# First router spread over the self attention's end and the first mixture; third stage's scales by aggregate and power

**Profile.** One profiled execution on the slowest core, in us unless ns is written; L12 is line 12 of the kernel. 1 busy time (PEld: TensorE's weight loads), 2 busy tenths in 40 slices (PEclk: granted clock), 3 DMA queues, 4 the chain that ended last, 5 costly groups with the idle time before them and its releaser, 6 DMA issues.

```text
span 551.0 us, 10850 instructions
## 1 busy us (share of the span) xinstructions
PE 477.9 (87%) x3702; PEld 360.9 (66%) x3702; DVE 383.5 (70%) x983; ACT 268.9 (49%) x502; POOL 288.8 (52%) x437
## 2 busy tenths in 40 slices
PE   3877879999998447999989998999799989898896
PEld 2765647676776346777767776768576766686674
DVE  5254458888886644785865678777877787678763
ACT  2131247777776125555436533644464447433452
POOL 6945698898850121555543545344444454343453
PEclk9995669999999656999979998999999999898999
DMA  7500000401010000200000000000000000000000
GB/s 164 176 4 0 2 1 3 107 4 51 3 51 3 2 0 0 49 0 2 1 1 0 2 0 2 1 0 0 0 0 1 1 1 1 21 0 20 1 19 20
DMA packets 19336, 9.80 MB, mean 18 GB/s; under 512 B 6519, under 2 KB 18776, under 8 KB 19288
## 3 DMA queue, kind: packets, MB, share of 16 engines
q1 hardware_dynamic: 17848, 8.84, 5.9%
q10 hardware_dynamic: 1440, 0.33, 0.3%
HBM read 8.12 MB, written 1.05 MB: 17 GB/s over the span
## 4 chain that ended last, share of the span: by engine, by line
PE 63%; DVE 19%; issue 7%; POOL 4%; ACT 4%; DMA 1%; ACTq 0%; DVEq 0%; POOLq 0%
PE PS L1608 10%; PE PS L1610 9%; PE PS L1609 9%; PE PS L1481 4%; DVE work L1164 3%; PE PS L1470 3%; PE PS L1475 3%; PE PS L1443 2%; PE PS L1515 2%; PE PS L1656 2%; PE PS L1458 2%; PE PS L1572 2%; DVE t_b L855 1%; DVE work L1169 1%; DMA w_nat<-in_L_xattn_Wq_dram 1%
## 5 line engine op out<-in xcount | busy, mean ns | idle before, releaser
L556 POOL TENSOR_TENSOR HLO<-work,HHI 128x512 fp32r<-128x512 f32 x112 | 145.5, 1299 | 183.4 <-ACT HHI L744 181.9
L751 ACT ACTIVATE work<-PS 128x512 f32<-128x512 f32 x112 | 66.8, 596 | 99.6 <-PE PS L1610 95.5
L1164 DVE TENSOR_TENSOR work<-work,PS 128x512 f32<-128x512 f32 x104 | 71.0, 683 | 56.9 <-PE PS L1656 37.3
L744 ACT ACTIVATE HHI<-work 128x512 fp32r<-128x512 f32 x111 | 69.5, 626 | 47.8 <-DVE work L1169 47.7
L1169 DVE TENSOR_TENSOR work<-PS,work 128x512 f32<-128x512 f32 x112 | 77.1, 691 | 11.4 <-ACT work L751 3.1
L960 DVE TENSOR_REDUCE nmax<-PS 128x4 f32<-128x512 f32 x64 | 42.4, 683 | 9.3 <-PE PS L1443 9.1
L1656 PE MATMUL PS<-CWT,sel 128*128 128x512 bf16 (+1 forms) x68 | 27.3, 402 | 18.7 <-DVE work L1164 18.7
L646 ACT ACTIVATE EX<-PS 128x512 f32<-128x512 f32 x64 | 35.2, 606 | 13.4 <-PE PS L1458 13.4
L1608 PE MATMUL PS<-HHI,W0H_down 128*128 128x512 f32 x72 | 35.7, 495 | 0.0
L1608 PE MATMUL PS<-H2H,W0H_gate 128*128 128x512 f32 (+1 forms) x72 | 32.7, 454 | 2.2 <-issue 1.5
L1608 PE MATMUL PS<-H2H,W0H_up 128*128 128x512 f32 (+1 forms) x72 | 30.1, 419 | 2.9 <-DVE work L1169 2.9
(11 more groups left out here) (322 smaller groups left out, 1211.0 us busy)
## 6 DMA issues: line engine op xcount, KB each, us to landing
X<-in_x_dram SPq DMA_DIRECT2D x4, 256.0 KB, 6.7
raw<-in_L_ffn_e_gate_dram SPq DMA_DIRECT2D x1, 1024.0 KB, 5.4
raw<-in_L_ffn_e_up_dram SPq DMA_DIRECT2D x1, 1024.0 KB, 7.7
out_dram<-X SPq DMA_DIRECT2D x4, 256.0 KB, 2.3
ctx_nat<-in_ctx_dram SPq DMA_DIRECT2D x2, 308.0 KB
raw<-in_L_ffn_We_gate_dram SPq DMA_DIRECT2D x1, 512.0 KB, 3.9
raw<-in_L_ffn_We_up_dram SPq DMA_DIRECT2D x1, 512.0 KB, 3.9
raw<-in_L_ffn_We_down_dram SPq DMA_DIRECT2D x1, 512.0 KB, 4.1
```

The lines of the kernel that those rows point to most:

```text
L556: pool.tensor_tensor(HLO[t][:], HH[k % 2][:], HHI[t][:].bitcast(F32), ALU.subtract).then_inc(m_sem["lo"], 1)
L744: act.activation(HHI[turn_of(m, g, k)][:], HH[k % 2][:], ACT.Copy).then_inc(S["hi"], 1)
L751: act.activation(SG[c % 2][:], PS[:, c % 2, :], ACT.Silu).then_inc(S["silu"], 1)
L1164: dve.tensor_tensor(SG[c % 2][:], SG[c % 2][:], PS[:, 4, :], ALU.mult).then_inc(S["scaled"], 1)
```

**Timings so far.**

| what | value |
|---|---|
| time, median of 3 runs | 547.34 us (547.19 to 547.41) |
| the profiled execution's own time | 552.77 us |
| its span in the trace | 551.0 us |
| mean granted TensorE clock | 0.924 of full speed |
| TensorE busy | 477.9 us (87%) |
| VectorE busy | 383.5 us (70%) |
| ScalarE busy | 268.9 us (49%) |
| GpSimd busy | 288.8 us (52%) |
| chain that ended last, by engine | PE 63%, DVE 19%, issue 7%, POOL 4%, ACT 4% |

**Reference program.**

```python
x = x + tanh(g_xattn[0]) * strided_cross_attention(layernorm(x), ctx)   # 16 heads, 4 keys each
x = x + tanh(g_ffn[0])   * ffn0(layernorm(x))
x = x + tanh(g_xattn[1]) * context_query_attention(layernorm(x), ctx)
x = x + tanh(g_ffn[1])   * moe1(layernorm(x))                           # 16 experts of 64, 2 chosen, and a shared one

def ffn0(X):
    X = X + self_attention(rmsnorm(X, norm1_w))     # 16 heads of 8
    h2 = rmsnorm(X, norm2_w)
    probs = softmax(h2 @ router_w)                  # the first router: 8 experts
    topw, topi = top_k(probs, 2)
    topw = softmax(topw)
    combine = sum(one_hot(topi, 8) * topw[..., None], axis=1)
    shared = (silu(h2 @ sh_gate) * (h2 @ sh_up)) @ sh_down
    eout = (silu(h2 @ e_gate) * (h2 @ e_up)) @ e_down        # for each of 8 experts of 256
    return X + shared + sum_over_experts(eout * combine)
```

**Modification.** The first router works on the first group alone while the attention ends, and on the other three inside the first mixture's chunks of the first group. The softmax's exponentials are got from tanh, as (1 + t) / (1 - t). The scales of the later groups' tokens are worked out on GpSimd. In the third stage the moments come from `bn_aggr`, and the inverse root from GpSimd's power with one Newton step. The turning of the second mixture's weights uses one PSUM bank, not two in turn. Some buffers of the attention are allocated in another order.

```diff
-    TB, RB, LB = (5, 7), ((0, 7), (5, 5)), (1, 5)
+    TB, RB = 7, ((4, 5, 5, 5), (5, 5, 5, 5))
...
@@ GpSimd @@
+            def token_scales(lo, n):
+
+                at = slice(lo, lo + n)
+                st, a_, b_, c_ = stats[:, at, :], p_a[:, 0:n], p_b[:, 0:n], p_c[:, 0:n]
+                pool.wait_ge(b_sem["zs"], lo + n)
+                pool.tensor_tensor(a_, st[:, :, 1], st[:, :, 1], ALU.mult)
+                pool.tensor_tensor(b_, st[:, :, 4], st[:, :, 4], ALU.mult)
+                step(pool.tensor_tensor(c_, st[:, :, 2], st[:, :, 5], ALU.add))
+                pool.tensor_scalar(c_, c_, 1.0 / D, RMS_EPS, ALU.mult, ALU.add)
+                step(pool.tensor_tensor(a_, a_, b_, ALU.add))
+                step(pool.tensor_scalar(a_, a_, 0.5, None, ALU.mult))
+                step(pool.tensor_tensor(a_, a_, c_, ALU.add))
+                inverse_root(rstd[:, at], a_, b_)
+                pool.sem_inc(r_sem[0]["scale"], 1)
+
             def low_tokens(m, g):
 
                 pool.wait_ge(r_sem[m]["ht"], g * 2 + 3)
                 at = bass.ds(g * GT, GT)
                 pool.tensor_tensor(H2L[:, at], HT[m][side(m, g)][:], H2H[:, at].bitcast(F32), ALU.subtract).then_inc(r_sem[m]["low"], 1)
 
-            for g in range(G):
-                low_tokens(0, g)
+            token_scales(GB, 2 * GB)
+            low_tokens(0, 0)
+            token_scales(3 * GB, GB)
...
+                def root(i=g):
+                    pool.wait_ge(c_sem["mv"], i + 2)
+                    pool.tensor_tensor(less_mean, gmoments[:, :, 0], wide(few[:, 2:3]), ALU.mult)
+                    chained(i, 1, pool.tensor_tensor(v, gmoments[:, :, 1], wide(few[:, 0:1]), ALU.add))
+                    pool.tensor_tensor(h, v, wide(less_half[:]), ALU.mult)
+                    chained(i, 2, pool.tensor_tensor(y, v, wide(less_half[:]), ALU.pow))
+
+                def better_root(i=g):
+                    chained(i, 3, pool.tensor_tensor(t, y, y, ALU.mult))
+                    chained(i, 4, pool.tensor_tensor(t, t, h, ALU.mult))
+                    chained(i, 5, pool.tensor_tensor(t, t, wide(few[:, 1:2]), ALU.add))
+                    chained(i, 6, pool.tensor_tensor(y, y, t, ALU.mult))
+                    pool.tensor_tensor(gnmr[:], less_mean, y, ALU.mult).then_inc(c_sem["sc"], 1)
...
+                of_end = ((21, lambda: root(G)), (21, lambda: better_root(G))) if is_last(g) else ()
+                return by_chunk((2, lambda: context(0)), (4, lambda: context(2)), (5, root), (6, better_root), (8, lambda: bias(0)),
+                                (10, lambda: bias(2)), *of_end, (23 if is_last(g) else 27, lambda: low_tokens(1, g)))
+
+            mixtures(pool, chunks, by_chunk((2, lambda: low_tokens(0, 1)), (5, lambda: low_tokens(0, 2)), (8, lambda: low_tokens(0, 3))), matching)
...
@@ ScalarE: the functions with their order, the old router taken out @@
+            def tangents(p):
+                act.wait_ge(r_sem[0]["e1"], 2 * p + 2)
+                act.activation(PR[:, routed(p), :], PR[:, routed(p), :], ACT.Tanh, scale=0.5).then_inc(r_sem[0]["e1"], 1)
+
+            def tangent_of_two(p):
+                act.wait_ge(r_sem[0]["e2"], 2 * p + 2)
+                act.activation(wsel[:, routed(p), 1], wsel[:, routed(p), 1], ACT.Tanh, scale=0.5).then_inc(r_sem[0]["e2"], 1)
+
+            def turned_weights(k, bank, lo, n):
+                act.wait_ge(r_sem[0]["ct"], k + 2)
+                act.activation(CWT[:, lo * P:(lo + n) * P], PS[:, bank, 0:n * P // 2].bitcast(BF16), ACT.Copy).then_inc(r_sem[0]["ct_sb"], 1)
...
             def slot(of):
                 if of(0) is not None:
                     exp(of(0), 0)
                     exp(of(0), 1)
+                if of(1) == B - 1:
+                    tangents(0)
+                if of(0) == B - 1:
+                    tangent_of_two(0)
                 if of(4) is not None:
                     turned_input(of(4))
                 if of(2) is not None:
@@ -696,6 +779,8 @@
                     turned_queries_less_maximum(of(1))
                 if of(4) is not None:
                     high_keys(of(4))
+                if of(3) == B - 1:
+                    turned_tokens(0, 0)
...
-            R = r_sem[0]
-            act.wait_ge(halved, 2)
-            for g in range(G):
-                turned_tokens(0, g)
-            act.wait_ge(R["e1"], 2)
-            act.activation(PR[:], PR[:], ACT.Exp).then_inc(R["e1"], 1)
...
+            mixtures(act, chunks, by_chunk(*((c, turn(t)) for t, c in enumerate(TURN_AT)), (0, lambda: turned_weights(0, 4, 0, GB)),
+                                           (1, lambda: turned_tokens(0, 1)), (4, lambda: turned_tokens(0, 2)), (7, lambda: turned_tokens(0, 3)),
+                                           (10, lambda: tangents(1)), (12, lambda: tangent_of_two(1)),
+                                           (15, lambda: turned_weights(1, 5, GB, 2 * GB)), (16, lambda: turned_weights(2, 5, 3 * GB, GB))), matching)
...
@@ VectorE @@
+            def mean_squares():
+                ta, tb, st = t_a[:, 0:GB], t_b[:, 0:GB], stats[:, 0:GB, :]
+                dve.wait_ge(b_sem["zs"], GB)
+                dve.tensor_tensor(tb, st[:, :, 1], st[:, :, 1], ALU.mult)
+                lnc(dve.tensor_tensor(ta, st[:, :, 2], st[:, :, 5], ALU.add))
...
+            def better_root():
+                ta, tb = t_a[:, 0:GB], t_b[:, 0:GB]
+                lnc(dve.scalar_tensor_tensor(out=tb, in0=ROOT, scalar=-0.5, in1=ROOT, op0=ALU.mult, op1=ALU.mult))
+                lnc(dve.tensor_tensor(tb, tb, ta, ALU.mult))
+                lnc(dve.scalar_tensor_tensor(out=ROOT, in0=tb, scalar=1.5, in1=ROOT, op0=ALU.add, op1=ALU.mult))
+
+            def scaled_tokens(g):
+                if g >= 1:
+                    dve.wait_ge(R0["scale"], 3 if g == G - 1 else 2)
+                if g >= 2:
+                    dve.wait_ge(R0["t"], g)
+                for j in range(GB):
+                    b = g * GB + j
+                    ins = dve.tensor_scalar(HG[0][g % 2][:, j, :], Z[:, b, :], rstd[:, b:b + 1], None, ALU.mult)
+                ins.then_inc(R0["h"], 1)
+
+            C0 = Chain(r_chain[0], 18)
+
+            def logits_of_group(g):
+                at = slice(g * GB, (g + 1) * GB)
+                dve.wait_ge(R0["lg"], g + 2)
+                dve.tensor_copy(LG[:, at, 0:E0], PS[:, RB[0][g], 0:GB * E0].rearrange("p (b e) -> p b e", b=GB)).then_inc(R0["lg_sb"], 1)
+                dve.wait_ge(R0["lg_sb"], g + 2)
+                for b in range(g * GB, (g + 1) * GB):
+                    ins = dve.max(top[:, b, :], LG[:, b, 0:E0])
+                ins.then_inc(R0["top"], 1)
+
+            def less_largest(p):
+                at = routed(p)
+                dve.wait_ge(R0["top"], 2 if p == 0 else G + 1)
+                dve.tensor_tensor(PR[:, at, 0:E0], LG[:, at, 0:E0], top[:, at, 0:1].broadcast_to([P, at.stop - at.start, E0]), ALU.subtract)
+                dve.tensor_tensor(PR[:, at, E0], top[:, at, 1], top[:, at, 0], ALU.subtract).then_inc(R0["e1"], 1)
+
+            def places(p):
+                at = routed(p)
+                nb = at.stop - at.start
+                C0.begin(p)
+                for b in range(at.start, at.stop):
+                    ins = dve.max_index(topi[:, b, :], top[:, b, :], LG[:, b, 0:E0])
+                C0(ins)
+                C0(dve.tensor_copy(topf[:, at, :], topi[:, at, 0:2]))
+                dve.wait_ge(consts, 3)
+                io = iota_e[:, 0:E0].unsqueeze(1).broadcast_to([P, nb, E0])
+                for k, to in ((0, comb), (1, combt)):
+                    C0(dve.tensor_tensor(to[:, at, 0:E0], io, topf[:, at, k:k + 1].broadcast_to([P, nb, E0]), ALU.is_equal))
...
+            def difference_of_two(p):
+
+                at = routed(p)
+                e, t = PR[:, at, :], t_b[:, at]
+                dve.wait_ge(R0["e1"], 2 * p + 3)
+                C0(dve.tensor_scalar(e, e, -1.0, 1.0, ALU.mult, ALU.add))
+                C0(dve.reciprocal(e, e))
...
+            def weights_in_place(p):
+                at = routed(p)
+                nb = at.stop - at.start
+                w0, w1, cm, ct = wsel[:, at, 0], wsel[:, at, 1], comb[:, at, 0:E0], combt[:, at, 0:E0]
+                dve.wait_ge(R0["e2"], 2 * p + 3)
+                C0(dve.tensor_scalar(w0, w1, -0.5, 0.5, ALU.mult, ALU.add))
...
+            def weights_in_pieces(p):
+                at = routed(p)
+                cm = comb[:, at, 0:E0]
+                high, middle, low = (CS[:, at, k * PIECE:k * PIECE + E0] for k in range(3))
+                C0(dve.tensor_copy(high, cm))
...
+                if of(1) == B - 1:
+                    weights_in_place(0)
+                    weights_in_pieces(0)
                 if of(1) is not None:
                     attended_tokens(of(1))
                 if of(3) is not None:
                     maximum_in_pieces(of(3))
                 if of(6) is not None:
                     queries_and_keys(of(6))
```

(196 more changed lines are left out.)

56 lines of the change are left out of this document (13 added, 43 removed).

**Outcome.** The edit saved 3.2% of the run time.

| | before | after |
|---|---|---|
| time, median of 4 runs | 547.38 us (547.19 to 548.38) | 530.0 us (527.13 to 533.26) |
| ratio, 95% interval | | 0.968 (0.9637 to 0.9724) |
| the profiled execution's own time, span | 552.77 us, 551.0 us | 529.87 us, 528.1 us |
| mean granted TensorE clock | 0.924 | 0.961 |

Executions over 1.5% above the fastest of the same kernel count as slow and are left out of the ratios and intervals, though not of the medians; the profiled executions of the kernel before and of one experiment, the spread router alone, are among the slow ones.

A forecast was written before the change was run, and what follows sets the result against it. The prediction took the serial first router before the first mixture, and VectorE's scales in the third stage, to hold the chain. Terms: -30.5 + 5 + 4 + 1 + 3 - 10 = -27.5, so 520 us, range 510 to 530.

The forecast's parts named there:

- The serial router removed: Between last attention row and first mixture: only the first group is routed ahead, during the attention, which removes about 28.5 us.
- 2 us more from the clock: First mixture's first chunks: they no longer start at the low 1.2 GHz clock, about 2 us less.
- The attention longer by 3 us: Attention, with TensorE and VectorE both loaded: the first group's router steps cost about 3 us there.
- The first mixture's first group longer by 10 us: Router work moved into the first mixture: TensorE's share about 5 us, new TensorE waits 4 us, GpSimd's last-group scales 1 us.
- The step that failed: First mixture: some 12 us of VectorE router work over 18 chunks nearly uses up its idle time; 4 us of waits allowed.
- The scales, forecast 10 us for five passes: Third stage: eight aggregates replace 18 chained VectorE steps, the rest goes to GpSimd; five passes at about 2 us save 10.
- The way to a slower kernel that the forecast named: VectorE's router steps stall TensorE 2 us per chunk, attention stretches 1 us per slot, GpSimd late: 549 us; slower, chance 0.03.

The follow-up runs named there:

- the spread router alone: The whole change with the third stage's scales put back to the 18 chained VectorE steps, first router still spread: median 538.84 us, ratio 0.9845.

**Why the forecast held in direction and was 10 us short of the time.**

The forecast was 520 us, 27.5 us less than before, in a range of 510 to 530; measured were 530.0 us, at the range's end. Its mechanism was right. **The gain has two causes that add up: the first router no longer stands between the attention and the first mixture, and the third stage's scales no longer hold VectorE in 18 chained steps.** Between the two traces, from the first attention row to the last chunk (of 128 hidden features) of the mixtures, the first took 29.1 us off the path and gave 18.1 back, to a longer attention (5.4) and a longer first group of the first mixture (12.7); the second took off 8.6: 19.6 us in all. Tried alone on the kernel before, the scales brought it to 539.26 us and shortened that stretch by 8.7 us; the spread router alone came to 538.84 us, and the kernel before beside them to 547.46 us. In medians that is 8.2 and 8.6 us, and the whole change is 17.4.

Term by term:

- **The serial router removed, forecast 28.5 us.** Held. From the last output projection's end to the first product of the mixture there were 28.8 us; now there is no gap.
- **2 us more from the clock, since the first chunks would start at full speed.** Failed, in two ways. In the changed kernel's trace the granted clock is full there, yet chunk 0 takes from its first product at 184.61 us to VectorE's product at 188.76 us, 4.15 us, as it took 4.18 us at the low clock. VectorE finished the bf16 pieces of the first group's weights only at 186.4 us, and TensorE's turning of them and ScalarE's copy had to follow: the gain went into a new wait. And the full clock is not assured: the one trace of the spread router alone shows 0.50 from 184.8 to 191 us, and is 2.2 us longer up to chunk 10. TensorE is only partly busy while the attention drains, 7.94 of the 12 us from 172 in the changed kernel.
- **The attention longer by 3 us.** Too little: measured to the last output projection it is 5.4 us longer. The forecast counted busy time on TensorE and VectorE and left out the order on ScalarE. Two tanh steps of 0.2 us stood ahead of exponentials in its list and made them wait 2.30 and 2.14 us for VectorE. With these two steps moved behind the exponentials the kernel took 524.11 us, and 3.8 of the 5.4 us were back.
- **The first mixture's first group longer by 10 us (TensorE 5, VectorE 4, GpSimd 1).** The sum was 2.7 us short, and its parts were off more. Measured is 12.7 us. TensorE's transposes and logits, put at 5 us, explain the first ten chunks' 4.9 us: TensorE is busy 26.44 of 27.4 us there, 3.9 us more than before, and waits 1.0 us for scaled tokens. VectorE was the mis-sized term: 4 us against 7.2. The step that failed set its 12 us of steps against its average idle time in the group; but they stand together in the chunks behind the tenth, where VectorE was busy 21.00 of 24.1 us and so set the pace. With that arithmetic left out the kernel took 521.1 us, and the stretch 16.9 us in place of 24.1. GpSimd's scales for the last group, put at 1 us, show no wait of TensorE.
- **The scales, forecast 10 us for five passes.** Nearly in its sum, 8.6 us, but the forecast counted waits, and of these only 5.8 us went: with the scales changed alone, TensorE's wait for the gate fell by 13.5 us, and 7.7 us of new waits for scaled tokens came. Some 2.6 us are clock, which the forecast did not count here; that the sum came so near is partly luck, and these 2.6 us rest on long executions of the kernels with the old scales. The first four passes gave it all, 9.6 us; the fifth, near the end, lost 1 us. There nothing hides GpSimd's part, and the first steps behind it took 3.00 us in place of 1.10.

These add up: 3.8 us less than forecast up to chunk 0, 2.7 in the first group, 1.4 in the scales, together 7.9 us. The other 2.2 us lie between the traces and the medians; the profiled execution before was 5.4 us above its median, and how much of that is start and how much clock is open.

The way to a slower kernel that the forecast named, 2 us of stall in each of 18 chunks and 1 us in each of ten slots of the attention, gives about 553 us by its own terms, 547.3 - 30.5 + 36 + 10 - 10, and not the 549 that it states. Measured were 7.2 us lost to such steps, and 5.4 us in the attention.

What is not settled: the 1.6 us of the attention's lengthening that ScalarE's order does not explain. Inserted steps stand on the chain there, among them TensorE's transposes of the first group's tokens (0.59 us at 159.48 us) and its logits (0.99 us at 169.82 us), and VectorE's scaled tokens (0.95 us at 153.92 us), but no run isolated them. That the first ten chunks' loss is TensorE's own work is read from its busy time and was not tried alone.

**What to carry to other kernels.**

A serial stage that is spread over a neighbour is paid for in that neighbour by whichever engine sets its pace in each part: price the added steps chunk by chunk, against the idle time of that chunk and not the average. When a short step that waits for another engine goes into an engine's list, all that stands behind it waits too, so its place counts more than its length. A chain moved to another engine gains where other work hides it, and can lose in the last pass, where nothing does.

**What the runs showed of the hardware.**

Some short VectorE steps lengthened when GpSimd's 512-element subtraction ran beside them, and they ended with it. The timeline of the changed kernel, four such steps, GpSimd's beside the third, and the last pass of the scales:

```profile
218.51 0.74 DVE L1129 CAST topf<-topi 128x24 f32<-128x24 uint32 x1
...
222.59 0.76 DVE L1143 TENSOR_SCALAR t_b<-t_b 128x12 f32<-128x12 f32 x1
...
228.38 1.29 POOL L583 TENSOR_TENSOR HLO<-work,HHI 128x512 fp32r<-128x512 f32 x1 [1.21 <-ACT HHI L803]
228.43 1.35 DVE L1155 TENSOR_TENSOR combt<-combt,wsel 128x96 f32<-128x96 f32 x1
...
232.30 1.29 DVE L1164 CAST CS<-comb 128x96 bf16<-128x96 f32 x1
...
473.64 2.48 POOL L583 TENSOR_TENSOR HLO<-work,HHI 128x512 fp32r<-128x512 f32 x2
473.72 3.00 DVE L1346 TENSOR_SCALAR HG<-X,grstd,gnmr 128x128 f32<-128x128 f32 x4 [2.01 <-POOL gnmr L607]
...
476.77 1.11 PE L1673 MATMUL PS<-identf,HG 128*128 128x128 f32 x4 [3.58 <-DVE HG L1346]
```

The product `combt` of 96 elements took 1.35 us and ended 0.1 us behind GpSimd's step; the like product just before it, of `comb`, took 0.27 us in the chain. Steps like the other three, two of them on fewer elements, took 0.17 to 0.20 us in this trace. By an estimate from these times the four are some 3.3 us longer than such steps alone; that is part of the 8.4 us (21.00 less 12.59) for which the routing arithmetic of the later three groups kept VectorE busy from chunk 10 to chunk 17, and the forecast had no term for it. Not all steps lengthened: a reduction of 96 elements (`t_b`, at 222.31 us) took 0.25 us beside such a subtraction. The four scalings of the last pass took 3.00 us and ended 0.6 us behind two such steps; in the kernel before the same four took 1.10 us, with no such step beside most of them:

```profile
499.31 1.10 DVE L1214 TENSOR_SCALAR HG<-X,grstd,gnmr 128x128 f32<-128x128 f32 x4
```

The chunks' products, which read PSUM, stayed at 0.69 us beside the same subtractions. The Trainium skill, GPSIMD Engine Reference, section "Specifications", says that GpSimd's SBUF interfaces are shared with VectorE, with contention for instructions "in a 2-port perf mode or with two SBUF inputs". The trace agrees for `combt`, which has two SBUF inputs, at 1.35 us; no run moved GpSimd's step away, so the cause is argued and not shown.

GpSimd's power of 128x8 elements took 1.64 us in the last pass, where its other steps of that size took 0.20 us. In the first four passes TensorE waits 4.3 us in all for the tokens scaled by it (1.8 for `XG`, 2.5 for `HG`); in the last pass, where TensorE waits 3.58 us, it is the longest piece between the aggregates, done at 470.0 us, and the scales, done at 473.7 us.
